# Second attention batch by batch, with batch 0's tail between batch 1's units

## The diff under test

The units run batch by batch: units 0 to 7 are batch 0, units 8 to 15 batch 1, and the loops over units are unrolled. Queries and keys of batch 0 are projected and stored first, V of batch 0 too. The row maxima run 28 tiles ahead instead of 32. Between batch 1's units 9 to 14 stand batch 0's RMS norm, projection, layer norm and routing, whose PSUM tiles take turns in the three banks of the row maxima. GpSimd squares the attention's rows after each unit, VectorE sums them. The source of the scatters moves to the last columns of W13, the weights of the last four experts, which are loaded after the scatters in each layer. Lambda is computed in the first mixture layer. The first two tiles of the second shared expert's first half are started earlier.

```diff
-            x, h = r % 2, r // 4
+            x, h = r % 2, r // 2 % 2
...
-        SRC = take(stack_mem, T * ROW).rearrange("p (t r) -> p t r", t=T)
+        ROUTE = (NE - NB) * C * 2 * INTER
+        at[0] = ROUTE
+        SRC = take(W13, T * ROW).rearrange("p (t r) -> p t r", t=T)
+        rpe = take(W13, TB * EPAD).rearrange("p (t e) -> p t e", t=TB)
+        mk = take(W13, TB * NE).rearrange("p (t e) -> p t e", t=TB)
+        wt = take(W13, TB * NE).rearrange("p (t e) -> p t e", t=TB)
...
+        HSQ = [take(WFF, P).rearrange("p (t d) -> p t d", t=TB) for _ in range(2)]
...
+        AHEAD = 28
+        UNITS = 16
...
+        SIDE_ROW = dict(xt0=200, xt1=204, out0=212, out1=216, ln0=236, ln1=240, route=256)
+        def row_bank(z):
+            return 3 + (z + sum(at_row <= z for at_row in SIDE_ROW.values())) % 3
+        def side_bank(name):
+            z = SIDE_ROW[name]
+            return 3 + (z + sum(at_row < z for at_row in SIDE_ROW.values())) % 3
...
+                sp.dma_start(W13[:, ROUTE:], d["w13"][:, ROUTE:]).then_inc(S["w13_tail"], 16)
...
+            def load_unit(u):
+                load_stack(1, u % 4, u % 8, u // 8)
             store_half(1, 0, 0)
-            store_part(1, 1, 0, 0)
             parts_stored(1, 0, 0)
-            load_stack(1, 0, 0, 0)
-            for c in range(1, 3):
-                store_part(1, 1, 0, c)
-            parts_stored(1, 1, 0)
-            load_stack(1, 1, 0, 1)
-            load_stack(1, 2, 1, 0)
+            load_unit(0)
+            store_half(1, 0, 1)
+            load_unit(1)
+            load_unit(2)
             max_rows(0, 0)
-            load_stack(1, 3, 1, 1)
+            store_half(1, 1, 0)
+            load_unit(3)
+            max_rows(1, 1)
+            store_half(1, 1, 1)
             for b in range(B):
-                store_half(1, b, 1)
-            max_rows(1, 1)
-            for b in range(B):
-                parts_stored(1, b, 1)
+                for h in range(2):
+                    if b + h:
+                        parts_stored(1, b, h)
             sp.dma_start(W13[:, 0:SCRATCH], d["w13"][:, 0:SCRATCH]).then_inc(S["w13_in"], 16)
-            with sp.Fori(0, 3) as i:
-                for r in range(4):
-                    sp.wait_ge(S["u1_scores"], 64 * i + 16 * r + 16)
-                    load_stack(1, r, 2 * i + 2 + r // 2, r % 2)
-                    max_rows(4 * i + r + 2, (r + 2) % 4)
+            for u in range(UNITS - 4):
+                sp.wait_ge(S["u1_scores"], 16 * u + 16)
+                load_unit(u + 4)
+                max_rows(u + 2, (u + 2) % 4)
...
             def post1():
-                ln_transposes(5, 0)
-                route_logits(1, 0)
-                turn_logits(1, 0)
-                positions(1, 0)
-                ln_transposes(5, 1)
+                for i in range(2):
+                    transpose_pair(6, 1, i, S["att_ready1"], i + 1, 4 + i)
+                for i in range(2):
+                    out_pair(1, 1, i)
+                first_half(1, 1)
+                for i in range(2):
+                    ln_pair(5, 1, i, 4 + i)
                 route_logits(1, 1)
                 turn_logits(1, 1)
+                positions(1, 1)
...
+                def bank_free(bank, z, side=None):
+                    for back in range(z - 1, max(z - 4, -1), -1):
+                        for name, ready, value in (("xt0", "xt_ready0", 13), ("xt1", "xt_ready0", 14), ("out0", "res_done0", 3),
+                                                   ("out1", "res_done0", 4), ("ln0", "xt_ready0", 15), ("ln1", "xt_ready0", 16)):
+                            if name != side and SIDE_ROW[name] == back + 1 and side_bank(name) == bank:
+                                pe.wait_ge(S[ready], value)
+                                return
+                        if row_bank(back) == bank:
+                            pe.wait_ge(S["u1_maxed"], back + 1)
+                            return
...
+                def post_first(u, j, m):
+                    at_y = (u, j, m)
+                    if at_y == (10, 2, 3):
+                        bank_free(side_bank("xt0"), SIDE_ROW["xt0"], "xt0")
+                        transpose_pair(6, 0, 0, S["att_ready0"], 1, side_bank("xt0"))
+                    elif at_y == (10, 3, 3):
+                        bank_free(side_bank("xt1"), SIDE_ROW["xt1"], "xt1")
+                        transpose_pair(6, 0, 1, S["att_ready0"], 2, side_bank("xt1"))
+                    elif at_y == (11, 1, 3):
+                        bank_free(side_bank("out0"), SIDE_ROW["out0"], "out0")
+                        out_pair(1, 0, 0, side_bank("out0"))
+                    elif at_y == (11, 2, 3):
+                        bank_free(side_bank("out1"), SIDE_ROW["out1"], "out1")
+                        out_pair(1, 0, 1, side_bank("out1"))
+                    elif at_y == (12, 3, 3):
+                        bank_free(side_bank("ln0"), SIDE_ROW["ln0"], "ln0")
+                        ln_pair(5, 0, 0, side_bank("ln0"))
+                    elif at_y == (13, 0, 3):
+                        bank_free(side_bank("ln1"), SIDE_ROW["ln1"], "ln1")
+                        ln_pair(5, 0, 1, side_bank("ln1"))
+                    elif at_y == (14, 0, 3):
+                        bank_free(side_bank("route"), SIDE_ROW["route"], "route")
+                        route_logits(1, 0)
+                    elif at_y == (14, 1, 1):
+                        turn_logits(1, 0)
+                    elif at_y == (14, 3, 3):
+                        positions(1, 0)
...
+                for r in range(4):
+                    xt_wait(LN_TURN[4], r // 2, r % 2)
                 pe.wait_ge(S["stack_pad01"], 1)
-                for x in range(16):
-                    row_scores(0, 0, 0, x, True)
-                turn_maxima(0, True)
-                for x in range(16):
-                    row_scores(1, 1, 0, x, True)
-                    if x % 2:
-                        project_v(x // 2)
+                for z in range(AHEAD):
+                    row_scores(z)
+                    if 8 <= z < 16 and z % 2:
+                        project_v((z - 9) // 2)
+                    if z == 19:
+                        pe.wait_ge(S["sp_rest"], T + 8)
+                        turn_maxima(0)
+                    if z >= 20 and z % 2 == 0:
+                        project_v(4 + (z - 20) // 2)
                 pe.wait_ge(S["a1_v"], T)
                 pe.wait_ge(S["stack_pad23"], 1)
-                for u4 in range(4):
-                    unit(0, u4, first=True)
-                with pe.Fori(1, 3) as i4:
-                    for u4 in range(4):
-                        unit(i4, u4)
-                for u4 in range(4):
-                    unit(3, u4, last=True)
-                av(15, 1, 3)
-                pe.wait_ge(S["u1_rows"], 15)
-                turn_rows(15, 1)
-                for i in range(2):
-                    transpose_pair(6, 0, i, S["att_ready0"], i + 1)
-                for i in range(2):
-                    out_pair(1, 0, i)
-                for i in range(2):
-                    transpose_pair(6, 1, i, S["att_ready1"], i + 1)
-                for i in range(2):
-                    out_pair(1, 1, i)
+                for u in range(UNITS):
+                    unit(u)
+                av(UNITS - 1, 3)
+                pe.wait_ge(S["u1_rows"], UNITS - 1)
+                turn_rows(UNITS - 1)
+                pe.wait_ge(S["sw13_in"], 32)
+                first_half(1, 0)
...
                 moments(3, 1)
                 norm(3, 1)
+                lambda_sums()
                 shift(0, 1)
                 choose(0, 1)
                 place(0, 1)
+                lambda_full()
...
             def post1():
-                residual(1, 0)
-                moments(5, 0)
-                norm(5, 0)
                 residual(1, 1)
                 moments(5, 1)
-                shift(1, 0)
-                choose(1, 0)
                 norm(5, 1)
-                place(1, 0)
                 shift(1, 1)
                 choose(1, 1)
                 place(1, 1)
...
+                def post_first(u, j, k):
+                    at_z = (u, j, k)
+                    if at_z == (9, 3, 3):
+                        inverse_rms(0)
+                    elif at_z == (10, 1, 3):
+                        scale_rows(0)
+                    elif at_z == (11, 2, 1):
+                        add_pair(1, 0, 0, side_bank("out0"))
+                    elif at_z == (11, 3, 1):
+                        add_pair(1, 0, 1, side_bank("out1"))
+                    elif at_z == (11, 3, 3):
+                        all_stats(1, 0)
+                    elif at_z == (12, 0, 3):
+                        moments(5, 0)
+                    elif at_z == (12, 2, 3):
+                        norm(5, 0)
+                    elif at_z == (14, 1, 3):
+                        shift(1, 0)
+                    elif at_z == (14, 2, 3):
+                        choose(1, 0)
```

(135 more changed lines are left out.)

374 lines of the change are left out of this document (191 added, 183 removed).

## What the kernel has to compute

```python
x = x + 0.5 * moe(layernorm(x))
x = x + diff_attention(layernorm(x))
x = x + 0.5 * moe(layernorm(x))

def diff_attention(x):                     # 16 heads, 2 maps of 8 channels each
    p1 = softmax(einsum('bthd,bshd->bhts', q1, k1) * scaling)
    p2 = softmax(einsum('bthd,bshd->bhts', q2, k2) * scaling)
    lam = exp(sum(lq1 * lk1)) - exp(sum(lq2 * lk2)) + LAMBDA_INIT
    a = p1 @ v - lam * (p2 @ v)
    a = a * rsqrt(mean(a * a, -1) + EPS) * subln_weight * (1 - LAMBDA_INIT)
    return a.reshape(B, T, 256) @ Wo.T

def moe(x):                                # 32 experts, 6 per row, 256 slots each
    top_w, top_i = top_k(softmax(x @ gate_w.T), 6)
    xbuf[slot of (row, expert)] = x[row]   # slots counted in the order of the rows
    y = sum over 6 of top_w * (silu(xbuf @ w1) * (xbuf @ w3)) @ w2
    return y + (silu(x @ sw1) * (x @ sw3)) @ sw2
```

## Where the time went without the edit

| What | Value |
|---|---|
| Time, median of 3 runs | 989.0 us (986.92 to 991.38) |
| The profiled execution's own time | 982.45 us |
| Its span in the profile | 980.6 us |
| TensorE busy | 804.4 us (82%) |
| VectorE busy | 509.1 us (52%) |
| ScalarE busy | 445.7 us (45%) |
| GpSimd busy | 378.9 us (39%) |
| Chain that ended last, by engine | PE 50%, issue 13%, DVE 12%, POOL 10%, DMA 9% |
| Row maxima (L1291, DVE) | 256 of 683 ns, 160.4 us |
| Exponentials (L1660, ACT) | 256 of 596 ns, 138.3 us |
| Scatters to the experts (L1757, POOL) | 96 of 983 ns, 94.4 us, for both layers |

### Its profile

One profiled execution on the slowest core, in us unless ns is written; L12 is line 12 of the kernel. 1 busy time (PEld: TensorE's weight loads), 2 busy tenths in 40 slices (PEclk: granted clock), 3 DMA queues, 4 the chain that ended last, 5 costly groups with the idle time before them and its releaser, 6 DMA issues.

```text
span 980.6 us, 14548 instructions
## 1 busy us (share of the span) xinstructions
PE 804.4 (82%) x4064; PEld 476.4 (49%) x4064; DVE 509.1 (52%) x1287; ACT 445.7 (45%) x908; POOL 378.9 (39%) x426
## 2 busy tenths in 40 slices
PE   6865778758699999947699999999577659999991
PEld 4532225536477777733243333332355437777770
DVE  5895897651133333305588888886762113333321
ACT  3256785321134444454167777778341114444440
POOL 1253000077346666652411111010027716666663
PEclk9976999789799999977699999999778969999996
DMA  8927679033557777759572111110013437777766
GB/s 262 323 96 189 195 215 421 25 111 138 163 110 149 147 140 150 150 109 115 121 238 66 45 45 43 36 32 2 1 61 131 142 108 146 151 146 151 149 112 160
DMA packets 107048, 129.82 MB, mean 132 GB/s; under 512 B 19128, under 2 KB 96888, under 8 KB 106104
## 3 DMA queue, kind: packets, MB, share of 16 engines
q1 hardware_dynamic: 83960, 98.24, 35.4%
q0 software_dynamic: 23040, 31.00, 19.1%
HBM read 72.79 MB, written 56.21 MB: 132 GB/s over the span
## 4 chain that ended last, share of the span: by engine, by line
PE 50%; issue 13%; DVE 12%; POOL 10%; DMA 9%; ACT 4%; SPq 2%; POOLq 1%; DVEq 0%; ACTq 0%
PE PS L742 13%; PE PS L767 8%; POOL xbuf L1757 8%; PE PS L868 6%; PE PS L843 5%; PE PS L827 5%; DMA y0b<-stack_mem,meta_i 3%; DVE nm L1291 2%; PE PS L730 2%; PE PS L754 2%; DMA parts<-W 1%; PE PS L431 1%; PE PS L519 1%; DMA stack_mem<-parts 1%; DMA y1b<-stack_mem,meta_i 1%
## 5 line engine op out<-in xcount | busy, mean ns | idle before, releaser
L742 PE MATMUL PS<-W,stack_mem 128*128 (+1 forms) x512 | 177.6, 471 | 3.1 <-DVE stack_mem L1235 3.1
L1291 DVE TENSOR_REDUCE nm<-PS 128x1 f32<-128x512 f32 x256 | 160.4, 683 | 30.8 <-PE PS L827 30.7
L1660 ACT ACTIVATE e_mem<-PS 128x512 f32<-128x512 f32 x256 | 138.3, 596 | 45.9 <-PE PS L868 45.0
L1252 DVE TENSOR_TENSOR e_mem<-e_mem,PS 128x176 f32<-128x176 f32 x128 | 43.3, 338 | 220.6 <-ACT e_mem L1602 191.0
L1757 POOL DMA_INDIRECT xbuf<-stack_mem,idx x96 | 94.4, 983 | 135.4 <-issue 82.1
L767 PE MATMUL PS<-stack_mem,e_mem 88*128 88x256 f32 x512 | 121.3, 380 | 2.1 <-ACT e_mem L1582 2.1
L742 PEld LDWEIGHTS PS<-W,stack_mem 128*128 128x128 f32 x512 | 94.3, 195 | 36.8 <-DVE stack_mem L1235 4.4
L1592 ACT ACTIVATE stack_mem<-PS,meta_w 128x256 f32<-128x256 f32 x128 | 53.7, 470 | 117.5 <-PE PS L767 117.5
L827 PE MATMUL PS<-stack_mem 96*128 96x512 bf16 x256 | 99.9, 398 | 6.3 <-DMA stack_mem<-parts 5.0
L767 PEld LDWEIGHTS PS<-stack_mem,e_mem 88*128 88x128 f32 x512 | 92.3, 190 | 13.1 <-ACT e_mem L1582 2.6
L868 PE MATMUL PS<-stack_mem 99*128 99x512 bf16 x256 | 95.9, 383 | 2.3 <-POOL VA L1794 1.0
(11 more groups left out here) (201 smaller groups left out, 1210.2 us busy)
## 6 DMA issues: line engine op xcount, KB each, us to landing
stack_mem<-xbuf SPq DMA_DIRECT2D x64, 289.0 KB, 3.7
stack_mem<-w_dram SPq DMA_DIRECT2D x64, 176.0 KB
xbuf<-empty SPq DMA_DIRECT2D x2, 4624.0 KB, 26.4
parts<-W SPq DMA_DIRECT2D x64, 128.0 KB
W<-w_dram SPq DMA_DIRECT2D x3, 2560.0 KB, 25.3
W<-w_dram SPq DMA_DIRECT2D x2, 3584.0 KB, 12.1
stack_mem<-parts SPq DMA_DIRECT2D x32, 192.0 KB
stack_mem<-parts SPq DMA_DIRECT2D x64, 96.0 KB
```

The source lines that it names most:

```text
L742: last = mm(PS[:, 2 + 2 * (k % 2) + s, 0:2 * INTER], XBT[k % 2][:, c, s * P:(s + 1) * P], W13[:, bass.ds(e * (C * 2 * INTER) + c * 2 * INT ...
L1291: v.tensor_reduce(nm[:, slot % 2, x // MU, x % MU:x % MU + 1], PS[:, 3 + RING[16 * slot + x], :], AX_X, ALU.max, negate=True).then_inc(S[" ...
L1660: act_fn(E[j % 2][:, m, :], PS[:, RING[16 * u4 + 4 * j + m], :], ACT.Exp, scale=SCALE1)\
```

## Measured

Run time went down by 0.63%.

The kernel takes 983.24 us, the median of 7 runs (980.66 to 983.74), against 989.0 us before (986.92 to 991.38). The ratio is 0.9937, with a 95% interval of 0.9921 to 0.9953. The forecast was 967 us. About a quarter of the forecast gain arrived.

A forecast was written before the change was run, and what follows sets the result against it. The prediction took TensorE to bound the unit loop, and a serial chain of tail and GpSimd scatters to bound the way behind it. It summed 989 - 26 - 7 + 11 = 967 us, range 955 to 979 us.

The forecast's parts named there:

- The tail: Behind the unit loop: batch 0's half and its 24 scatters leave the path, so the experts start 26 us earlier.
- The price of the side work: In the unit loop, units 9 to 15: batch 0's added work and the engines' waits lengthen it by 11 us.
- TensorE's own work: In the unit loop: half of 18.51 us at clock 0.68 is added, 6.3 us at full clock.
- all waits of the engines for each other: In the unit loop: TensorE and VectorE wait for each other over three shared banks; 4.7 of the 11 us.
- The rival of the forecast: From unit 9, VectorE blocks on ScalarE's square roots: loop 40 us longer, 996 us; slower by over 0.5%: chance 0.03.
- The start: Before unit 0's wait for V ends: four fewer maxima and an earlier projection of V give about 7 us.

## Looking back

### Why the prediction was right in the tail and wrong in the loop

The change came out faster, as forecast, but at 983.2 us instead of 967: a gain of 5.8 us instead of 22. The main cause is that the loop over the 16 attention units grew by 30.8 us (194.4 to 225.2) where 11 were forecast, and so gave back the 30.2 us that the tail behind it lost (102.1 to 71.9).

- **The tail, forecast 26 us shorter, measured 30.2: right in its mechanism, lucky in its size.** The forecast said that batch 1's chain alone (norm, projection, layer norm, routing) would follow the loop, that 24 scatters would no longer be the last to end, and that the shared expert would set the start of the experts. Batch 1's chain took 30.6 us to the shared expert's first gate, and the shared expert 37.9 us (755.40 to 793.27) where 39 were forecast. The scatters ended 6.6 us ahead of it. But with batch 0's work put back behind the loop the tail took 94.8 us, so only 22.9 us of the gain are the interleaving, to which the forecast gave all 26. The other 7.3 came from a part for which the forecast has no term: GpSimd squares each unit's rows inside the loop, and the copy of the last unit's output no longer stands behind a square root that waits for VectorE's squares. It comes 1.2 us after the last exponential instead of 7.2. This is read from the traces; it was not tried by itself.

- **The price of the side work, forecast as 11 us, measured 19.4: this term failed.** The side work is batch 0's norm, projection, layer norm and routing between batch 1's units. With it put back behind the loop, units 10 to 15 took 71.2 us; with it between the units they took 90.6. The forecast gave TensorE's own work 6.3 us, and so left 4.7 for all waits of the engines for each other. With the reload of W13 moved behind the loop, where the profile shows no fall of the clock in these units, the price is 17.7 us: 8.0 of TensorE's busy time and 9.7 of idle time. So the work was sized nearly right, and the step that failed is the waits, which cost twice what the forecast gave them. TensorE stood idle for 0.4 of 50.3 us in units 10 to 13 before; now it is idle for 9.1 us there (66.15 long, 57.09 busy). Each side tile takes one of three banks until VectorE or ScalarE has emptied it, and each square root stops the exponentials for two table loads. A free share of an engine's time is no free time at the moment when another engine needs its answer. With TensorE's, VectorE's and ScalarE's side work cut in turn, these four units shrank by 3.6, 2.1 and 3.5 us: no single engine is to blame, and each part lay on the path. The rival of the forecast, a loop longer by 40 us because VectorE blocks on ScalarE's square roots, did not come: with the roots replaced by copies these units shrank by 1.9 to 3.5 us.

- **A wait that the forecast did not have: 9.6 us.** The reload of 3584 KB of W13 moved in the queue, from 4.2 us before the first exponential of the loop's second unit to 3.7 us behind it. There it stands 4 us ahead of the 12 KB of row maxima that the third unit (unit 2) waits for. TensorE stood for 7.75 us, and its granted clock fell to half until after unit 2 had begun (0.85 in its window). With the reload issued behind the loop and nothing else changed, units 1 and 2 took 24.9 us instead of 34.8, and the kernel took 969.7 us, 1.7% under the kernel before on the same chip. The forecast has no term for what stands behind what in the sync engine's queue.

- **The start, forecast 7 us shorter, measured 3.0.** From the first row score to the first transposed score the gain was 6.2 us (25.2 to 19.0), close to the forecast. But the first row score itself came 3.3 us later after the layer's first addition. In the profiles of six variants of the changed kernel with the same start it came 50.3 to 51.2 us after the last expert's first product, against 49.8 before and 53.4 in the profile of after, so most of this loss belongs to that one execution; the whole stage was 4.1 to 5.9 us shorter in them than before. The stores that the first unit's operands wait for were issued behind the clearing of the experts' buffer in the same queue; this was not tried by itself.

### What to carry to other kernels

Before work is moved under a loop that one engine bounds, count for each moved step what that engine will wait for, not only what it will execute: in four units here 6.5 us of added work came with 9 us of waits, and the interleaving earned 5 us instead of the 15 that were forecast. When a program for a DMA queue is reordered, list for every small transfer that someone waits for the bulk transfers that stand ahead of it, and send bulk loads that nobody needs soon at a place where nothing urgent follows: that one line, the reload of 3584 KB issued behind the loop, was worth some 11 us, about twice the whole change.

### What the hardware showed beyond the forecast

- While TensorE stood for 7.75 us in the wait for the maxima, its granted clock fell to half. The windows of units 1 and 2 show 0.86 over 20.38 us and 0.85 over 14.44 us, which makes some 10 us at the lower level, and the lower clock cost unit 2 another 1.8 us (14.4 against 12.7). With the reload behind the loop the same units ran at 1.00 and took 24.9 us.
- GpSimd's squares ran beside VectorE's row maxima without slowing them. GpSimd was busy 23.94 us in the seven units 3 to 9, or 3.4 a unit against 1.3 before; the maxima kept their 683 ns, and the units took 12.7 us, against 12.6 before.
- The kernel's executions spread over 4.5 us before (986.92 to 991.38), and the profiled execution was 4.5 us below the fastest of them. A comparison of two spans would have shown the change as 1.1 us slower; the repeated times showed otherwise.
